# The last six feed-forward chunks of a mixture-of-experts kernel: subtractions, matmul order and the last output regrouped

## The edit

- The low halves of F0 to F2 and G0 to G2 are all made by VectorE (`by_dve`); before, GpSimd made F0, F1, F2 and G1.
- In positions 36 to 38 of the last tile the down projections follow two chunks behind (`END_LAG`) instead of three. By that the last expert's output is complete one chunk sooner, and VectorE adds it to `acc` and makes `y_lo` ahead of the product of F2.
- TensorE runs two small matmuls (128x128, result unused) ahead of G0, and its order is G0, G1, down F2, G2, down G0, turn back tile 2, down G1, down G2; before it was down F2, G0, G1, G2, turn back, the three downs.
- ScalarE's order is `y_hi`, high F2, silu G0, silu G1, high G0, silu G2, high G1, `fT`, high G2; before it was high F2, `y_hi`, `fT`, and silu, high of each G chunk in turn. VectorE's order is regrouped to match.
- The last output (tile 3) is read out of PSUM, turned back, added and stored in two halves of 256 columns.

```diff
--- before.py
+++ after.py
@@ -50,6 +50,9 @@
 
 LAG = 5
 LAST_LAG = 3
+
+END_LAG = 2
+IDLE_END = 2
 RING = 6
 
 
@@ -128,7 +131,7 @@
     for g in range(BASE[NT]):
         t = TILE_OF[g]
         p = g - BASE[t]
-        due = p - (LAST_LAG if t == NT - 1 else LAG)
+        due = p - (LAG if t < NT - 1 else LAST_LAG if p < NE else END_LAG)
         if t < NT - 1 and p >= EXP_SLOT + 2:
             due = max(due, EXP_SLOT - 1)
         if t < NT - 1 and p >= GELU_SLOT + 1:
@@ -139,7 +142,10 @@
 
     def by_dve(g):
         t = TILE_OF[g]
-        return g - BASE[t] in (low_dve_first if t == 0 else LOW_DVE)
+        pos = g - BASE[t]
+        if t == NT or t == NT - 1 and pos >= NE:
+            return True
+        return pos in (low_dve_first if t == 0 else LOW_DVE)
 
     masked = ((0, 0, P), (0, S, 2 * S), (1, 0, S), (1, S + P, 2 * S), (2, 0, P), (2, S + P, 2 * S))
     assert LB == 2
@@ -369,11 +375,18 @@
         def low_bank(n):
             return (gate_ps[:, 0, :], gate_ps[:, 1, :], up_ps[:, 0, :])[n % 3]
 
-        def ffn_out(t):
-
-            return fT[:, :] if t < NT - 1 else acc[:, :]
+        def ffn_out():
+
+            return fT[:, :]
 
         ffn1_ps = (up_ps[:, 1, 0:H1], down_ps[:, 0, 0:H1], down_ps[:, 1, 0:H1])
+
+        def last_rows(i):
+
+            return slice((NT - 1) * NBLK + i * LB, (NT - 1) * NBLK + (i + 1) * LB)
+
+        def last_turn_bank(i):
+            return (bank_a[:, 0:S], gate_ps[:, (CHUNKS - 2) % 2, 0:S])[i]
 
         block = ctx.enter_context(nc.Block())
 
@@ -393,10 +406,12 @@
 
         @block.sync
         def _(sp):
+            def store_rows(rows, done):
+                sp.wait_ge(out_ok, done)
+                sp.dma_start(out_tiles[:, rows, :], x1_all[:, rows, :]).then_inc(stored, 16)
+
             def store_tile(t):
-                sp.wait_ge(out_ok, t + 1)
-                rows = slice(t * NBLK, (t + 1) * NBLK)
-                sp.dma_start(out_tiles[:, rows, :], x1_all[:, rows, :]).then_inc(stored, 16)
+                store_rows(slice(t * NBLK, (t + 1) * NBLK), t + 1)
 
             def load_tile(t):
                 sp.wait_ge(x1_ok, NBLK * t)
@@ -437,8 +452,9 @@
                 load_tile(t + 1)
                 store_tile(t - 1)
             store_tile(NT - 2)
-            store_tile(NT - 1)
-            sp.wait_ge(stored, 16 * NT)
+            for i in range(2):
+                store_rows(last_rows(i), NT + i)
+            sp.wait_ge(stored, 16 * (NT + 1))
 
 
         def raw_count(e):
@@ -652,12 +668,17 @@
 
             def ffn_take(t):
                 act.wait_ge(down_ok, LAST_OF[t, "ffn"] + 1)
-                if t < NT - 1:
-                    at_least(act, fps_ok, t)
-                else:
-                    act.wait_ge(ylo_ok, NT)
-                act.activation(ffn_out(t), down_ps[:, BANK[t, "ffn"], :], ACT.Copy, scale=STEP * STEP)\
+                at_least(act, fps_ok, t)
+                act.activation(ffn_out(), down_ps[:, BANK[t, "ffn"], :], ACT.Copy, scale=STEP * STEP)\
                     .then_inc(fT_ok, 1)
+
+            def last_take():
+                act.wait_ge(down_ok, CHUNKS)
+                act.wait_ge(ylo_ok, NT)
+                for i in range(2):
+                    cols = slice(i * S, (i + 1) * S)
+                    act.activation(acc[:, cols], down_ps[:, BANK[NT - 1, "ffn"], cols], ACT.Copy, scale=STEP * STEP)\
+                        .then_inc(fT_ok, 1)
 
             def tile(t, ahead):
                 for pos in range(len(SEQ[t])):
@@ -678,7 +699,8 @@
                         split_high(*SPLIT_FIRST[pos])
                 if ahead is not None:
                     layer0(END, ahead)
-                high(BASE[t + 1] - 1)
+                if t < NT - 1:
+                    high(BASE[t + 1] - 1)
 
             act.dma_start(cw1[:, :], c_w1).then_inc(cw_in, 16)
             act.dma_start(cb1[:, :], c_b1.rearrange("(a o) -> a o", o=1)).then_inc(first_in, 16)
@@ -707,11 +729,15 @@
             for t in range(NT):
                 tile(t, t + 1 if t + 1 < NT else None)
             mixture_high(NT - 1)
+            high(BASE[NT] - 1)
+            gate_silu(BASE[NT])
+            gate_silu(BASE[NT] + 1)
+            high(BASE[NT])
+            gate_silu(BASE[NT] + 2)
+            high(BASE[NT] + 1)
             ffn_take(NT - 2)
-            for g in range(BASE[NT], CHUNKS):
-                gate_silu(g)
-                high(g)
-            ffn_take(NT - 1)
+            high(BASE[NT] + 2)
+            last_take()
 
 
         @block.vector
@@ -986,9 +1012,17 @@
                 dve.wait_ge(fps_ok, t + 1)
                 dve.wait_ge(x1kept, t + 1)
                 rows = x1_all[:, t * NBLK:(t + 1) * NBLK, :]
-                bank = bank_a if t == NT - 1 else bank_b
-                dve.tensor_tensor(rows, bank[:, :].rearrange("p (j d) -> p j d", j=NBLK), rows, ALU.add)\
+                dve.tensor_tensor(rows, bank_b[:, :].rearrange("p (j d) -> p j d", j=NBLK), rows, ALU.add)\
                     .then_inc(out_ok, 1)
+
+            def last_output():
+
+                dve.wait_ge(x1kept, NT)
+                for i in range(2):
+                    dve.wait_ge(fps_ok, NT + i)
+                    rows = x1_all[:, last_rows(i), :]
+                    dve.tensor_tensor(rows, last_turn_bank(i).rearrange("p (j d) -> p j d", j=LB), rows, ALU.add)\
+                        .then_inc(out_ok, 1)
 
             def take(first, last):
 
@@ -1007,6 +1041,8 @@
                         output(t - 1)
                     if ahead is not None and pos == GELU_SLOT:
                         layer0(pos, ahead)
+                    if g == BASE[NT] - 1:
+                        mixture_low(NT - 1)
                     multiply(g)
                     if t > 0 and pos == 3:
                         mixture_low(t - 1)
@@ -1032,14 +1068,15 @@
                     mixture_scalars()
             for t in range(NT):
                 tile(t, t + 1 if t + 1 < NT else None)
-            mix(NT - 1, NX - 1)
-            mixture_low(NT - 1)
-            for g in range(BASE[NT], CHUNKS):
-                multiply(g)
-                if by_dve(g):
-                    low(g)
+            low(BASE[NT] - 1)
+            multiply(BASE[NT])
+            multiply(BASE[NT] + 1)
+            low(BASE[NT])
+            multiply(BASE[NT] + 2)
+            low(BASE[NT] + 1)
+            low(BASE[NT] + 2)
             output(NT - 2)
-            output(NT - 1)
+            last_output()
 
 
         @block.tensor
@@ -1228,10 +1265,17 @@
                 pe.wait_ge(fT_ok, t + 1)
                 if t < NT - 2:
                     pe.wait_ge(z_ok, NBLK * (t + 2) + NBLK - 1)
-                bank = bank_a if t == NT - 1 else bank_b
                 for j in range(NBLK):
-                    ins = pe.transpose(bank[:, j * P:(j + 1) * P], ffn_out(t)[:, j * P:(j + 1) * P], ident[:, :])
+                    ins = pe.transpose(bank_b[:, j * P:(j + 1) * P], ffn_out()[:, j * P:(j + 1) * P], ident[:, :])
                 ins.then_inc(fps_ok, 1)
+
+            def last_turn_back():
+                for i in range(2):
+                    pe.wait_ge(fT_ok, NT + i)
+                    for j in range(LB):
+                        ins = pe.transpose(last_turn_bank(i)[:, j * P:(j + 1) * P],
+                                           acc[:, (i * LB + j) * P:(i * LB + j + 1) * P], ident[:, :])
+                    ins.then_inc(fps_ok, 1)
 
             def downs(first, last):
                 for g in range(first, last + 1):
@@ -1285,12 +1329,17 @@
             pe.wait_ge(wlo_ok, 3 * EXPERTS_BEFORE)
             for t in range(NT):
                 tile(t, t + 1 if t + 1 < NT else None)
-            downs(DUE[-1] + 1, BASE[NT] - 1)
-            for g in range(BASE[NT], CHUNKS):
-                gate_up(g)
+            downs(DUE[-1] + 1, BASE[NT] - 2)
+            pe.wait_ge(silu_ok, BASE[NT] - 1)
+            idle(IDLE_END, gate_ps[:, BASE[NT] % 2, :])
+            gate_up(BASE[NT])
+            gate_up(BASE[NT] + 1)
+            down(BASE[NT] - 1)
+            gate_up(BASE[NT] + 2)
+            down(BASE[NT])
             turn_back(NT - 2)
-            downs(BASE[NT], CHUNKS - 1)
-            turn_back(NT - 1)
+            downs(BASE[NT] + 1, CHUNKS - 1)
+            last_turn_back()
 
 
 _INS = ["x", "itok_B_0_2", "fside_Bx8_0", "condB_sharedgateprob", "L0_cond_W1", "L0_cond_b1", "L0_cond_v",
```

## The program it belongs to

```python
def _L1_cond_ref(hidden_states, gating_probs, shared_gate_prob, Wg, Wu, Wd, Sg, Su, Sd):
    h = hidden_states
    g = jnp.einsum('bsd,edf->ebsf', h, Wg)
    u = jnp.einsum('bsd,edf->ebsf', h, Wu)
    expert_outs = jnp.einsum('ebsf,efd->ebsd', jax.nn.silu(g) * u, Wd)
    expert_output = jnp.einsum('be,ebsd->bsd', gating_probs, expert_outs)
    shared = jnp.einsum('bsf,fd->bsd', jax.nn.silu(h @ Sg) * (h @ Su), Sd)
    sg = shared_gate_prob[:, :, None]
    return (1.0 - sg) * expert_output + sg * shared

def _L1_ffn_ref(x, w_gate, w_up, w_down):      # weights are integers times 1/127
    gate = jnp.einsum('bsd,hd->bsh', x, wg)
    up = jnp.einsum('bsd,hd->bsh', x, wu)
    h = jax.nn.silu(gate) * up
    return jnp.einsum('bsh,dh->bsd', h, wd)

x = x + _L0_ffn_ref(_L0_cond_ref(x, ...), ...)
x = x + _L1_ffn_ref(_L1_cond_ref(x, ...), L1_ffn_w_gate, L1_ffn_w_up, L1_ffn_w_down)
```

## Baseline

| | before |
|---|---|
| median of 3 runs | 442.18 us (441.34 to 442.84) |
| the profiled execution | 440.28 us, span of the core 438.5 us |
| TensorE busy | 407.6 us (93% of the span) |
| VectorE, ScalarE, GpSimd busy | 293.4, 286.7, 199.5 us |
| granted TensorE clock, mean | 0.996 |
| chain that ended last | PE 47%, DVE 19%, ACT 17%, issue 12%, POOL 4% |

### Its profile

One profiled execution on the slowest core, in us unless ns is written; L12 is line 12 of the kernel. 1 busy time (PEld: TensorE's weight loads), 2 busy tenths in 40 slices (PEclk: granted clock), 3 DMA queues, 4 the chain that ended last, 5 costly groups with the idle time before them and its releaser, 6 DMA issues.

```text
span 438.5 us, 6085 instructions
## 1 busy us (share of the span) xinstructions
PE 407.6 (93%) x1909; PEld 305.2 (70%) x1913; DVE 293.4 (67%) x618; ACT 286.7 (65%) x497; POOL 199.5 (45%) x211
## 2 busy tenths in 40 slices
PE   8888799989899998999999998999999999999984
PEld 5656566867567766777677766777677888888852
DVE  3789368689796565867995575867985654544543
ACT  5388765777788447487696547577696555555553
POOL 8311162526355463533546552643656245355431
PEclk9999999999999999999999999999999999999989
DMA  7551301021000000000000000000000000000001
GB/s 243 145 147 48 97 25 49 25 70 51 1 1 0 26 0 0 2 0 1 25 0 2 24 1 0 1 1 1 25 1 0 1 0 2 0 0 1 1 0 51
DMA packets 14769, 11.73 MB, mean 27 GB/s; under 512 B 1424, under 2 KB 11920, under 8 KB 14736
## 3 DMA queue, kind: packets, MB, share of 16 engines
q1 hardware_dynamic: 14496, 11.32, 8.9%
q10 hardware_dynamic: 240, 0.02, 0.0%
HBM read 10.28 MB, written 1.05 MB: 26 GB/s over the span
## 4 chain that ended last, share of the span: by engine, by line
PE 47%; DVE 19%; ACT 17%; issue 12%; POOL 4%; another core or an unknown queue 0%; ACTq 0%; DVEq 0%; POOLq 0%
DVE silu L960 8%; ACT silu L646 6%; PE gate_ps L1167 5%; PE up_ps L1167 5%; PE down_ps L1167 5%; PE up_ps L1168 5%; PE down_ps L1168 5%; PE gate_ps L1168 4%; PE down_ps L1170 4%; PE up_ps L1170 4%; PE gate_ps L1170 4%; ACT h_hi L639 3%; DVE lnx L871 2%; ACT L646 1%; ACT hid L616 1%
## 5 line engine op out<-in xcount | busy, mean ns | idle before, releaser
L546 POOL TENSOR_TENSOR h_lo<-silu,h_hi 128x512 fp32r<-128x512 f32 x115 | 153.5, 1335 | 166.7 <-ACT h_hi L639 166.5
L960 DVE TENSOR_TENSOR silu<-silu,up_ps 128x512 f32<-128x512 f32 x156 | 106.8, 684 | 101.0 <-ACT silu L646 52.1
L639 ACT ACTIVATE h_hi<-silu 128x512 fp32r<-128x512 f32 x156 | 98.4, 631 | 109.2 <-DVE silu L960 109.2
L646 ACT ACTIVATE silu<-gate_ps 128x512 f32<-128x512 f32 x156 | 91.3, 586 | 13.3 <-PE gate_ps L1170 7.6
L1167 PE MATMUL gate_ps<-xT_hi,wx_hi 128*128 128x512 f32 x140 | 61.2, 437 | 2.7 <-ACT silu L646 2.4
L1167 PE MATMUL up_ps<-xT_hi,wx_hi 128*128 128x512 f32 x144 | 58.8, 408 | 3.0 <-DVE silu L960 2.8
L1167 PE MATMUL down_ps<-h_hi,wx_hi 128*128 128x512 f32 x144 | 57.2, 397 | 0.0
L1170 PE MATMUL down_ps<-h_hi,wx_lo 128*128 128x512 f32 x144 | 56.9, 395 | 0.0
L1170 PE MATMUL up_ps<-xT_hi,wx_lo 128*128 128x512 f32 x144 | 56.9, 395 | 0.0
L1168 PE MATMUL down_ps<-h_lo,wx_hi 128*128 128x512 f32 x144 | 56.8, 395 | 0.0
L1168 PE MATMUL up_ps<-xT_lo,wx_hi 128*128 128x512 f32 x144 | 56.7, 394 | 0.0
(11 more groups left out here) (203 smaller groups left out, 580.1 us busy)
## 6 DMA issues: line engine op xcount, KB each, us to landing
stage<-in_L_cond_Wg SPq DMA_DIRECT2D x8, 256.0 KB, 3.5
stage<-in_L_cond_Wu SPq DMA_DIRECT2D x8, 256.0 KB, 2.7
stage<-in_L_cond_Wd SPq DMA_DIRECT2D x8, 256.0 KB, 3.4
xin<-in_x SPq DMA_DIRECT2D x4, 256.0 KB, 2.7
out<-x_all SPq DMA_DIRECT2D x4, 256.0 KB, 2.2
x_all<-in_L_ffn_w SPq DMA_DIRECT2D x2, 256.0 KB, 3.7
b_bc<-in_L_ffn_b SPq DMA_DIRECT2D x1, 256.0 KB, 5.0
g_bc<-in_L_ffn_ln_g SPq DMA_DIRECT2D x1, 256.0 KB, 5.0
```

The costliest lines, as they stand in the source:

```text
L546: pool.tensor_tensor(h_lo[:, g % RING, :], prod[:, g % 3, :], h_hi[:, g % RING, :].bitcast(F32), ALU.subtract).then_inc(lo_pool_ok, 1)
L639: act.activation(h_hi[:, g % RING, :], prod[:, g % 3, :], ACT.Copy).then_inc(hi_ok, 1)
L646: act.activation(silu[:, g % 3, :], gate_ps[:, g % 2, :], ACT.Silu, scale=step).then_inc(silu_ok, 1)
L960: dve.tensor_tensor(prod[:, g % 3, :], silu[:, g % 3, :], up_ps[:, g % 2, :], ALU.mult)\
```

## Expected

TensorE was taken as full to about 416 us, then one chain through all engines as setting the end. Savings of 2.0, 1.5 and 0.5 us sum to 4.0, taking 442.18 to 438.2 us, range 436.8 to 440.2.

## Timing with the edit

Change in run time: -0.86%.

| | before | after |
|---|---|---|
| median, 10 runs of each | 441.82 us (441.34 to 444.63) | 438.21 us (436.94 to 440.27) |
| span of the profiled execution | 438.5 us | 435.2 us |

The ratio of the times is 0.9914, 95% interval 0.9889 to 0.9939: faster by 3.8 us, between 2.7 and 4.9. That is under 1% of the time, but clear of the noise.

What follows compares the result with a forecast made beforehand.

Steps and rivals of the forecast that it cites:

- The picture it started from: Whole kernel: TensorE full to about 416 us, then one chain through all engines sets the end, TensorE mostly waiting.
- Step 1: Change-over from F2 to G0: earlier last mixing and y_lo start G0 1.9 us sooner, its product 2.0 us sooner.
- Step 2: Product of G0 to end of last low half: reordered ScalarE and VectorE work takes 4.45 us for 5.94, 1.5 less.
- Step 3: Last output: copy, turn and addition in overlapping halves, about 0.5 us less; last store stays 2.7 us behind the addition.
- The way to the other side: Downs of G: clock stays at half while VectorE's low halves hold up y_lo, eating the 4 us: 442.8; slower 0.03.

## Looking back

### Why the prediction was right, and where its terms were off

Some words first. F0 to F2 are the feed-forward chunks of tile 2, G0 to G2 those of tile 3, the last work of all. In a chunk TensorE makes gate and up, ScalarE the silu, VectorE the product with up, ScalarE its high half, VectorE or GpSimd the low half, and TensorE the down projection. The last mixing completes the input of G0, and y_lo is that input's low half, which G0 waits for. fT is ScalarE's copy of tile 2's output. The tail is the time from the first gate matmul of F0 to the end; times are from the profiled execution of each kernel.

**Predicted was 438.2 us, measured were 438.21.** The sum held (4.0 us; the tail lost 4.11), but not every term, and that the two agree to 0.01 us is luck. The sum was taken off 442.18 us, a median of three runs, where the median of ten was 441.82, so the medians lie 3.6 us apart; and the terms that were too small and too large nearly cancel.

**The main cause.** The kernel's end is one chain through TensorE, ScalarE and VectorE, and the change moves the last mixing, and with it y_lo, ahead of the product of F2. That is the larger of two causes: with the mixing put back behind the product of F2, and all else as changed, the tail was 21.78 us for 18.40, so 0.73 of the gain of 4.11 was left. That cost had two parts, told apart by filling TensorE's wait with small unused matmuls: with the clock held at 1.00 the tail was 19.97. So 1.57 us were the later y_lo itself, and 1.81 came with the clock, at half in G0 and G1 because TensorE had waited 1.76 us for y_lo; 0.20 of the 1.81 are in the last store, whose time varied without it, so the clock's part is nearer 1.6. The second cause is the order in G0 to G2: with product and low half, and silu and high half, chunk by chunk again, that stretch took 6.41 us for 4.32. 0.48 of that was fT ahead of the last silu, which that run alone had. The other 1.61 is what the stretch gained from before (5.93) to after. The costs of taking single parts out overlap, and add up to more than 4.11.

**A ladder from before to after.** Before 22.51; with TensorE's gaps filled and the clock held, 21.97 (-0.54). With the new order, the lows on VectorE and the output in halves, but late mixing, the clock held as well, 19.97 (-2.00: 1.38 in G0 to G2, 0.49 in the output, and 0.13 in the rest; 0.20 of the output's part is a fall of the clock at the end of the execution with 21.97). With the early mixing, 18.40 (-1.57). What a part is worth hangs on the others: the fallen clock in G0 and G1 cost 0.73 us in the order of before (0.54 in the tail, with that fall at the end), where ScalarE and VectorE were the limit once the product of G0 was out, and about 1.6 in the new one with the late mixing, where the engines follow TensorE closely.

**The picture it started from was too simple.** It said that from 416 us on TensorE mostly waits. In the trace of before TensorE did not pause up to 421.5 us, and from there to the end of the last addition it was busy for 8.91 of 14.27 us, a part of that at half the clock. No term of the sum rests on it.

**Step 1, the change-over: right in kind, product of G0 mis-sized.** It said G0 1.9 us sooner and its product 2.0, with the clock's own gain swallowed by F2's work on ScalarE and VectorE. G0 came 1.82 sooner (6.99 us behind the first matmul of F0 for 8.81), its product 2.32 (8.61 for 10.93). What failed is how much of the clock's gain F2's work on ScalarE and VectorE would swallow: it said 0.7 of 0.8 us, and it was about 0.25 of 0.75. With TensorE's gaps filled, the product of G0 started 1.37 us behind G0 in the order of before, where it had been 2.12 at half the clock; in the changed kernel it was 1.62, as the product of G0 stood right behind the low half of F2 (424.80, then 425.41). A part of that error is that VectorE starts such operations 0.61 us apart though each is shown with 0.69 (y_lo at 422.81, the product of F2 at 423.42), and I had set them end to end.

**Step 2, G0 to G2: right.** It said 1.5 us less, with six VectorE operations nearly back to back and one wait on ScalarE; it was 1.61 (5.93 to 4.32). The trace has that wait, 0.23 us ahead of the last low half. With product and low half, and silu and high half, chunk by chunk again, the 1.61 were gone, which puts it down to the order.

**Step 3, the output in halves: mis-sized.** It said 0.5 us; it gave 0.30 (2.92 to 2.62 from the last low half to the last addition). A half is not half the time: the two copies take 0.66 us for 0.60 in one piece, an addition of a half 0.42 for 0.69. The store behind it, told as unchanged, took 2.85 for 2.73 and in the other kernels 2.72 to 3.18, so splitting it gained nothing that shows.

**The way to the other side** was a clock that falls again while VectorE, with every low half, holds up y_lo; it was given 442.8 us, though losing all of the 4.0 gives only 442.2. VectorE did not hold up y_lo: it stood idle for 0.31 us ahead of it, waiting for y_hi. Nor did the clock fall: it was 1.00 from the first matmul of G0 to the last down projection. The shorter wait alone does that. Without the two small matmuls the clock was 1.00 as well and the last addition ended at 15.50 us for 15.55. This danger was real all the same: with the late mixing the clock fell and took about 1.6 us. The two levels are 1.2 and 2.4 GHz, and in the traces matmuls of 512 columns start 0.43 and 0.23 us apart. The Trainium skill, in TensorE: Matmul & The Clock Gate, "Wait — 56ns, not 53.3ns?", gives 426.7 and 215.7 ns for the two; the trace agrees with the first and is a little longer in the second.

**The low halves on VectorE** are the third and smallest part. With F0, F1, F2 and G1 back on GpSimd the tail was 19.37, 0.97 more. The prediction had seen only y_lo stretched beside GpSimd (0.86 us for 0.69 in that run). Most of it, 0.79 us, came from G0 to G2: GpSimd's low half of F2 took 1.29 us, and down F2 and, behind it in TensorE's list, the gate of G2 waited for that, so that silu G2 started at 10.85 us for 10.08.

### What to carry to other kernels

At the end of a kernel, where the engines wait for each other, look for the operation that opens the next stage (here y_lo) and put it ahead of the work that nothing waits for yet. Then interleave two chunks on each engine, so that one's handover covers the other's wait. Price a wait of TensorE twice, once as time and once as the clock that may fall behind it (here it fell behind a wait of 1.76 us, and did not behind one of 1.46 in the kernel before), and measure from an anchor near the change: here code ahead of the change moved by up to 2.9 us from one profiled execution to another.

### What the runs showed of the hardware

- A VectorE subtraction of two SBUF operands that started while GpSimd's subtraction ran ended 0.53 to 0.55 us behind it in all four cases. Before, GpSimd's ran from 422.73 to 423.99 and y_lo ended at 424.54, 0.55 later. With the lows back on GpSimd, those ended at 423.16 and 430.14, and VectorE's at 423.70 and 430.68, 0.54 later each. In the kernel before with its gaps filled it was 0.53. That looks like waiting for the whole operation, not like sharing. The product of G0, which reads `up_ps` in PSUM, ran beside a GpSimd subtraction in 0.69 us in the kernel with the lows back on GpSimd (425.57 beside 425.05), as alone. The Trainium skill, in SBUF — State Buffer, "SBUF: two separate sides", says the same of a VectorE operation with two SBUF inputs beside a GpSimd one that reads SBUF: they share a port pair that is an exclusive lock, and the loser fully blocks. These rows agree; none was made to test it. GpSimd's subtraction in the kernel before:

```profile
422.73 1.26 POOL L546 TENSOR_TENSOR h_lo<-silu,h_hi 128x512 fp32r<-128x512 f32 x1 [0.60 <-ACT h_hi L639]
```

GpSimd's subtraction and VectorE's y_lo in the kernel with the lows back on GpSimd:

```profile
421.89 1.27 POOL L560 TENSOR_TENSOR h_lo<-silu,h_hi 128x512 fp32r<-128x512 f32 x1 [0.75 <-ACT h_hi L653]
...
422.84 0.86 DVE L1006 TENSOR_TENSOR y_lo<-acc,y_hi 128x512 fp32r<-128x512 f32 x1 [0.91 <-ACT y_hi L665]
```

- The clock fell in G0 and G1 behind waits of TensorE of 0.78 and 1.15 us in the kernel before, and behind one of 1.76 with the mixing put back; it stayed at 1.00 behind 0.35 and 0.41 us in the changed kernel without its two small matmuls, and with the longer waits filled by matmuls of 128 columns. The length of one wait does not tell it alone: in the kernel before the down projection of G1 waited 1.46 us for GpSimd, and the clock stayed at 1.00 from 430 to 436 us. In the kernel in chunk order a wait of 1.56 ahead of the last down projection was followed by 0.50 in 435 to 437.
